# A graph network's last mixture of experts: the nodes' sums gathered at the end of the attention, the mixing a stage of its own

## The chip, the cores and the metric

The kernel runs on one core of a Trainium2 chip. The metric is the device time of one execution in microseconds (us). A time is the median of several executions, and the profile comes from one more execution of the same program.

## What is computed

The reference is a network over 12500 nodes (256 features) and 200000 edges: a graph layer, a routed mixture of eight experts, a second graph layer, and at the end a mixture of four experts whose gate is a graph attention. Only that end matters here:

```python
h = (x_flat @ W_gat).reshape(M, HEADS, NUM_EXPERTS)       # M = 12500, 4 heads, 4 experts
e = leaky_relu(a_src[src] + a_dst[dst])                    # over 131072 edges and the 12500 loops
ee = exp(e - e_max[dst])
alpha = ee / (segment_sum(ee, dst) + 1e-16)[dst]
agg = segment_sum(h[src] * alpha[:, :, None], dst).reshape(M, 16) + b_gat
scores = layernorm(agg).reshape(M, HEADS, NUM_EXPERTS).mean(1)
topk_s, topk_i = top_k(scores, 2)
w = softmax(topk_s)
for ei in range(4):
    g = where(topk_i == ei, w, 0).sum(-1)
    out = out + g[:, None] * (gelu(x @ W1[ei] + b1[ei]) @ W2[ei] + b2[ei])
return x + out
```

## The kernel before

Nodes lie in 98 tiles of 128 (`TILES`, P = 128). The program is a row of stages; a stage ends by clearing its semaphores and with a barrier of all engines (line 73), so nothing of the next stage begins before all of the one before has ended. Inside a stage each engine has an instruction stream of its own, written out by hand, and semaphores order them. The two stages at the end are `attend` and `mix_experts`.

`attend` does two things side by side. TensorE, ScalarE and VectorE compute all four experts for every node and SyncE stores their rows to `expert_rows` in HBM (a row of 4 x 256 numbers for each node). GpSimd gathers, in 1122 indirect DMAs of 128 rows each (line 1669), the attention's records, and VectorE runs segmented scans over them in 33 blocks; their running sums go to `attended` (`res`) in HBM. Every node's sums stand in one row of `attended`, the last of its segment; `last_i` holds for each node the number of that row (line 1915). After the last block a tail joins what runs over from one partition to the next: GpSimd gathers a row for each partition (line 1674), VectorE mends it, and GpSimd scatters it back (line 1676) and waits for that. Then the stage ends.

`mix_experts` then runs over the 98 tiles in 14 groups of seven (`GROUP`). Its parts:

- GpSimd gathers the nodes' sums, one indirect DMA for each tile into `nodes[:, t, :]` (lines 1994 and 1995), 98 in a row, with a semaphore for each block of 14 tiles.
- SyncE loads three small rows (line 2002), then three groups ahead (`YB` = 3): 896 KB of x into `rows` (line 2005) and 3584 KB of expert rows into `made` (line 2006). Then for each group it waits until the group is mixed, stores it (line 2012), waits for the store of the group before where the buffer of x needs that (`XB` = 4, line 2015), and loads the group three ahead.
- VectorE computes the gates in seven blocks of 14 tiles (`gates(m)`, lines 2060 to 2103): the sums divided by their weights, the layer norm, the mean over heads, the best two experts, their softmax. ScalarE gives the square root and the exponential (lines 2040 and 2042). The first block comes before the first tile; each further block stands in VectorE's order after the seventh tile of the block before (line 2110), ScalarE's part likewise (line 2047).
- For each tile ScalarE makes three diagonals, the identity scaled by the gates of experts 1 to 3 (line 2053). TensorE adds up in PSUM the identity times x (line 2030) and the three diagonals times the expert rows (line 2033). Each of these fp32 matmuls stands in the trace as two records. VectorE adds expert 0 times its gate and writes the result over x (line 2113). There are four sum buffers and four sets of diagonals (`R` = 4).

Of the kernel before, what the change touches and what calls it, by code (L numbers as in the profile page):

```python
# [8 lines left out]
P = 128  # L9
N, D = 12500, 256  # L10
TILES = -(-N // P)
NPAD = TILES * P
BUCKETS = TILES + 1
GROUP = 7
# [1583 lines left out]
def attend(nc, k, a, table, words, src, dst, fields, res, last_i, f, ys):  # L1598
# [15 lines left out]
    with Stage(nc) as s:  # L1614
# [5 lines left out]
        ends, base = s.sb("ends", [P, P], F32), s.sb("base", [P, 1], F32)  # L1620
# [35 lines left out]
        own, chain, freed, shifted, exped, made, run, based, ended, turned, tail_done, tail_turned, tail_exp, tail_exped, joined_done, carried, row_in, row_exp, row_exped, row_done, row_out = (  # L1656
            s.sem(n) for n in ("own", "chain", "freed", "shifted", "exped", "made", "run", "based", "ended", "turned", "tail_done", "tail_turned", "tail_exp",
                               "tail_exped", "joined_done", "carried", "row_in", "row_exp", "row_exped", "row_done", "row_out"))
        by_row = res[0:P * GREC, :].rearrange("(p c) w -> p c w", p=P)
        at = lambda index: bass.IndirectOffsetOnAxis(ap=index, axis=0)  # L1660
        with nc.Block() as block:
            @block.gpsimd
            def _(pool):
# [13 lines left out]
                pool.wait_ge(row_out, 16)  # L1677

# [285 lines left out]
def mix_experts(nc, k, a, res, last_i, x, ys, result):  # L1964
# [4 lines left out]
    W, T, E, M = HEADS * GEXP, TILES, GEXP, 2 * GROUP  # L1969
    S, TURNS = W + HEADS, TILES // M  # L1970
# [3 lines left out]
    with Stage(nc) as s:  # L1974
        nodes = s.sb("nodes", [P, T, GROWS], F32)
        v, sq = s.sb("v", [P, M, W], F32), s.sb("sq", [P, M, W], F32)
        rec = s.sb("rec", [P, M, HEADS], F32)
        row = [s.sb(f"row{n}", [P, W], F32) for n in range(3)]
        m1, m2, b, var = (s.sb(n, [P, M], F32) for n in ("m1", "m2", "b", "var"))
        sc, hot1, hot2, pick = (s.sb(n, [P, M, E], F32) for n in ("sc", "hot1", "hot2", "pick"))  # L1980
        order, gate = s.sb("order", [P, E], F32), s.sb("gate", [P, T, E], F32)
        rows = [s.sb(f"rows{n}", [P, GROUP, D], F32) for n in range(XB)]
        made = [s.sb(f"made{n}", [P, GROUP, E * D], F32) for n in range(YB)]
        diag = [s.sb(f"diag{n}", [P, E - 1, P], F32) for n in range(R)]
        sum_ps = [s.ps(f"sum_ps{n}", [P, 512]) for n in range(R)]
        x_in, y_in, sent = ([s.sem(f"{n}{h}") for h in range(c)] for n, c in (("x_in", XB), ("y_in", YB), ("sent", XB)))
        nodes_in = [s.sem(f"nodes_in{m}") for m in range(TURNS)]
        loaded, chain, var_done, std_done, gap_done, exped, gated, drawn, summed, mixed = (s.sem(n) for n in (
            "loaded", "chain", "var_done", "std_done", "gap_done", "exped", "gated", "drawn", "summed", "mixed"))
        with nc.Block() as block:  # L1990
            @block.gpsimd
            def _(pool):
                for t in range(T):
                    pool.indirect_dma_start(out=nodes[:, t, :], out_offset=None, in_=res,  # L1994
                                            in_offset=bass.IndirectOffsetOnAxis(ap=last_i[:, t:t + 1], axis=0)).then_inc(nodes_in[t // M], 16)
                for m in range(TURNS):
                    pool.wait_ge(nodes_in[m], M * 16)

# [21 lines left out]
            @block.tensor  # L2020
            def _(pe):
                for t in range(T):
                    g, j = t // GROUP, t % GROUP
                    if j == 0:
                        pe.wait_ge(x_in[g % XB], (g // XB + 1) * 16)
                        pe.wait_ge(y_in[g % YB], (g // YB + 1) * 16)
                    if t >= R:
                        pe.wait_ge(mixed, t - R + 1)
                    out = sum_ps[t % R][:, 0:D]
                    nc.tensor.matmul(out, k.ident[:, :], rows[g % XB][:, j, :], start=True, stop=False)  # L2030
                    pe.wait_ge(drawn, t + 1)
                    for n in range(1, E):
                        ins = nc.tensor.matmul(out, diag[t % R][:, n - 1, :], made[g % YB][:, j, n * D:(n + 1) * D], start=False, stop=n == E - 1)  # L2033
                    ins.then_inc(summed, 1)

            @block.scalar
            def _(act):
                def roots(m):
                    act.wait_ge(var_done, m + 1)
                    nc.scalar.activation(var[:, :], var[:, :], ACT.Sqrt, bias=k.eps[:, :]).then_inc(std_done, 1)  # L2040
                    act.wait_ge(gap_done, m + 1)
                    nc.scalar.activation(b[:, :], m2[:, :], ACT.Exp).then_inc(exped, 1)

                roots(0)
# [12 lines left out]
            def _(dve):  # L2057
                link = Chain(dve, chain)

                def gates(m):  # L2060
                    total, gate_m = nodes[:, m * M:(m + 1) * M, 0:S], gate[:, m * M:(m + 1) * M, :]
                    dve.wait_ge(nodes_in[m], M * 16)
                    link(nc.vector.tensor_scalar(rec[:, :, :], total[:, :, W:S], 1e-16, None, ALU.add))
                    link(nc.vector.reciprocal(rec[:, :, :], rec[:, :, :]))  # L2064
                    link(nc.vector.tensor_tensor(v[:, :, :].rearrange("p t (h e) -> p t h e", h=HEADS), total[:, :, 0:W].rearrange("p t (h e) -> p t h e", h=HEADS),
                                                 bc(rec[:, :, :], E, 3), ALU.mult))
                    link(nc.vector.tensor_tensor(v[:, :, :], v[:, :, :], bc(row[0][:, :], M, 1), ALU.add))

                    link(nc.vector.tensor_reduce(m1[:, :], v[:, :, :], AX.X, ALU.add))
                    link(nc.vector.tensor_scalar(m1[:, :], m1[:, :], 1.0 / W, None, ALU.mult))  # L2070
                    link(nc.vector.tensor_tensor(v[:, :, :], v[:, :, :], bc(m1[:, :], W), ALU.subtract))  # L2071
                    link(nc.vector.tensor_tensor(sq[:, :, :], v[:, :, :], v[:, :, :], ALU.mult))
                    link(nc.vector.tensor_reduce(var[:, :], sq[:, :, :], AX.X, ALU.add))
                    link(nc.vector.tensor_scalar(var[:, :], var[:, :], 1.0 / W, None, ALU.mult))
                    dve.sem_inc(var_done, 1)
                    dve.wait_ge(std_done, m + 1)
                    link(nc.vector.reciprocal(var[:, :], var[:, :]))
                    link(nc.vector.tensor_tensor(v[:, :, :], v[:, :, :], bc(var[:, :], W), ALU.mult))
                    link(nc.vector.tensor_tensor(v[:, :, :], v[:, :, :], bc(row[1][:, :], M, 1), ALU.mult))
                    link(nc.vector.tensor_tensor(v[:, :, :], v[:, :, :], bc(row[2][:, :], M, 1), ALU.add))  # L2080

                    link(nc.vector.tensor_reduce(sc[:, :, :], v[:, :, :].rearrange("p t (h e) -> p t e h", h=HEADS), AX.X, ALU.add))  # L2082
                    link(nc.vector.tensor_scalar(sc[:, :, :], sc[:, :, :], 1.0 / HEADS, None, ALU.mult))
                    for top, hot in ((m1, hot1), (m2, hot2)):
                        link(nc.vector.tensor_reduce(top[:, :], sc[:, :, :], AX.X, ALU.max))  # L2085

                        link(nc.vector.tensor_tensor(pick[:, :, :], sc[:, :, :], bc(top[:, :], E), ALU.is_equal))  # L2087
                        link(nc.vector.tensor_tensor(pick[:, :, :], pick[:, :, :], bc(order[:, :], M, 1), ALU.mult))  # L2088
                        link(nc.vector.tensor_reduce(b[:, :], pick[:, :, :], AX.X, ALU.max))  # L2089
                        link(nc.vector.tensor_tensor(hot[:, :, :], pick[:, :, :], bc(b[:, :], E), ALU.is_equal))  # L2090
                        if top is m1:
                            link(nc.vector.scalar_tensor_tensor(sc[:, :, :], hot[:, :, :], -1e30, sc[:, :, :], ALU.mult, ALU.add))

                    link(nc.vector.tensor_tensor(m2[:, :], m2[:, :], m1[:, :], ALU.subtract))
                    dve.sem_inc(gap_done, 1)
                    dve.wait_ge(exped, m + 1)
                    link(nc.vector.tensor_scalar(m1[:, :], b[:, :], 1.0, None, ALU.add))
                    link(nc.vector.reciprocal(m1[:, :], m1[:, :]))
                    link(nc.vector.tensor_tensor(b[:, :], b[:, :], m1[:, :], ALU.mult))
                    link(nc.vector.tensor_tensor(hot1[:, :, :], hot1[:, :, :], bc(m1[:, :], E), ALU.mult))  # L2100
# [145 lines left out]
```

## Time and profile before

| | us |
|---|---|
| median of three runs | 8375.09 (8365.04, 8375.09, 8848.36) |
| profiled execution | 8373.02 |
| its span, first to last instruction | 8371.3 |
| mean granted TensorE clock, share of full speed | 0.817 |

Busy over the span: TensorE 5659.1 us (68%), GpSimd 5109.6 (61%), VectorE 4710.2 (56%), ScalarE 3741.9 (45%). The stage of the mixing covers the last 291 us of the span. The profile names an instruction by the line, the engine, and out<-in by the program's names. PE is TensorE, PEld its weight load, DVE VectorE, ACT ScalarE, POOL GpSimd, SP SyncE; SPq is SyncE's queue, where a time is that of issuing a DMA, not of its data. In brackets stands how long the engine was idle before an instruction, and what ended that. Granted clock 1.0 is 2.4 GHz, 0.5 is 1.2 GHz.

### The profile page before, as it was taken

The page shows a single profiled execution, that of the slowest core. Times are in us where ns is not written, and L with a number is a line of the kernel's source. Part 1 is how long each engine was busy: PE and PEld are TensorE (multiplying, and loading weights), DVE is VectorE, ACT ScalarE, POOL GpSimd, SP SyncE. Part 2 cuts the span into 40 slices and gives each one's busy share as a digit, 9 for nine tenths or more (in the row PEclk, how much of TensorE's full clock was granted, in tenths as well). Part 3 has the DMA queues.
Part 4 walks back from the last instruction along what each step waited for, and adds up shares of the span by engine and source line. Part 5 has one row for each costly group of instructions (what it writes and reads, how often), then busy time and mean ns, then how long its engine had stood idle before and what let it go on. Part 6 is the DMA issues. An engine that isn't in the chain of part 4 may idle for free. (4 is left out here: it accounts for less than half of the span.)

```text
span 8371.3 us, 94076 instructions
## 1 busy us (share of the span) xinstructions
PE 5659.1 (68%) x21918; PEld 4429.8 (53%) x21918; DVE 4710.2 (56%) x8946; ACT 3741.9 (45%) x9836; POOL 5109.6 (61%) x4772
## 2 busy tenths in 40 slices
PE   5455555655557999954455655555555999999957
PEld 4344444444455666633344444444445888787846
DVE  5355556555576889837544444444566444444334
ACT  3466666666632222213366666666632222222224
POOL 2677777777732222214277777777744777777761
PEclk8677777777758999987677777777775999999978
DMA  4333434333331111125333333333326222222247
GB/s 143 92 112 112 115 113 115 113 101 102 100 108 59 51 41 51 41 63 159 113 104 104 103 103 103 104 104 104 101 74 189 61 60 59 57 55 59 62 131 270
DMA packets 534102, 818.15 MB, mean 98 GB/s; under 512 B 120051, under 2 KB 404840, under 8 KB 533384
## 3 DMA queue, kind: packets, MB, share of 16 engines
q0 software_dynamic: 200736, 454.79, 20.3%
q1 hardware_dynamic: 332844, 357.36, 13.3%
q8 instruction: 212, 3.47, 0.2%
q14 instruction: 310, 2.54, 0.1%
HBM read 606.86 MB, written 206.47 MB: 97 GB/s over the span
## 5 line engine op out<-in xcount | busy, mean ns | idle before, releaser
L784 PE MATMUL part<-rows,spread 128*128 x6656 | 2286.1, 518 | 1746.6 <-SPq L724 1563.5
L784 PEld LDWEIGHTS part<-rows,spread 128*128 128x128 f32 x6656 | 1755.6, 270 | 2274.7 <-issue 1908.8
L763 DVE TENSOR_TENSOR agg<-agg,part 128x256 f32 x3328 | 1403.5, 422 | 1877.4 <-PE part L784 1557.3
L746 POOL DMA_INDIRECT rows<-f,row x1568 | 1569.6, 1001 | 505.5 <-issue 477.4
L746 POOL DMA_INDIRECT rows<-h,row x1568 | 1530.5, 976 | 506.3 <-issue 477.3
L803 ACT ACTIVATE spread<-iota,place 128x128 f32<-128x128 f32 x3328 | 1016.9, 388 | 1619.2 <-PE part L784 1440.2
L1669 POOL DMA_INDIRECT rows<-gat,src x1122 | 1257.6, 1121 | 341.9 <-issue 341.9
L809 ACT ACTIVATE spread<-spread,weight 128x128 f32<-128x128 f32 x3328 | 1017.3, 388 | 13.7
L1744 PE MATMUL hid_ps<-ft,w 128*128 128x256 f32 x3136 | 739.1, 388 | 66.5 <-ACT hid L1801 51.2
L1754 PE MATMUL y_ps<-w,hid 128*128 128x256 f32 x3136 | 718.3, 383 | 0.0
L534 POOL COPY spare<-pay 128x1024 f32<-128x1024 f32 x105 | 222.3, 2117 | 785.6 <-DVE pay L521 505.6
L1801 ACT ACTIVATE hid<-hid_ps,b 128x256 f32<-128x256 f32 x784 | 322.9, 472 | 784.2 <-PE hid_ps L1744 783.4
L1744 PEld LDWEIGHTS hid_ps<-ft,w 128*128 128x128 f32 x3136 | 588.9, 193 | 150.9 <-ACT hid L1801 61.9
L1754 PEld LDWEIGHTS y_ps<-w,hid 128*128 128x128 f32 x3136 | 605.1, 193 | 84.7
L805 ACT ACTIVATE spread<-spread,ones 128x1024 f32<-128x1024 f32 x416 | 477.5, 1148 | 13.5
L1328 PE MATMUL y_ps<-w2s,hid 128*128 128x256 f32 x2048 | 476.3, 386 | 0.0
L1313 PE MATMUL hid_ps<-xt,w1s 128*128 128x512 f32 x1024 | 448.0, 594 | 3.3 <-DMA b2s<-in_L_ffn_b 3.3
L1888 DVE TENSOR_TENSOR y<-y_ps,b 128x512 f32<-128x512 f32 x196 | 135.3, 690 | 555.2 <-PE y_ps L1754 554.6
L1328 PEld LDWEIGHTS y_ps<-w2s,hid 128*128 128x128 f32 x2048 | 378.8, 190 | 88.5 <-issue 32.2
L515 DVE TENSOR_TENSOR key<-key 128x1024 f32<-128x1024 f32 (+1 forms) x342 | 414.1, 1211 | 5.9
L516 DVE TENSOR_TENSOR key<-key 128x1024 f32<-128x1024 f32 (+1 forms) x342 | 337.7, 987 | 11.8
L1349 ACT ACTIVATE hid<-hid_ps,b1s 128x512 f32<-128x512 f32 x256 | 175.9, 687 | 336.1 <-PE hid_ps L1313 336.1
(375 smaller groups left out, 6245.0 us busy)
## 6 DMA issues: line engine op xcount, KB each, us to landing
x<-x SPq DMA_DIRECT2D x56, 896.0 KB, 8.5
expert_rows<-y SPq DMA_DIRECT2D x196, 256.0 KB
made<-expert_rows SPq DMA_DIRECT2D x14, 3584.0 KB, 17.5
rows<-f,row POOLq DMA_INDIRECT x1568, 2.8
rows<-h,row POOLq DMA_INDIRECT x1568, 2.8
rows<-gat,src POOLq DMA_INDIRECT x1122
xbuf<-zero SPq DMA_DIRECT2D x128, 128.0 KB
x<-xbuf SPq DMA_DIRECT2D x32, 512.0 KB
```

What stands on the lines that cost most here:

```text
L515: link(nc.vector.tensor_tensor(b[:, :, 0, :], a[:, :, 0, :], a[:, :, 1, :], ALU.min))
L746: pool.indirect_dma_start(out=rows[:, u, :], out_offset=None, in_=table, in_offset=bass.IndirectOffsetOnAxis(ap=q.row[:, c:c + 1], axis=0) ...
L763: nc.vector.tensor_tensor(sum_t, sum_t, part[:, p % NB, 0:D], ALU.add).then_inc(added, 1)
L784: nc.tensor.matmul(part[:, p % NB, 0:D], spread[:, p % (2 * BANKS), :], row_p, start=True, stop=True).then_inc(multiplied, 1)
L803: nc.scalar.activation(spread[:, p % (2 * BANKS), :], k.iota[:, :], ACT.Square, bias=q.place[:, p:p + 1]).then_inc(squared, 1)
L805: nc.scalar.activation(spread[:, h, :], spread[:, h, :], ACT.Relu, scale=-1.0, bias=k.ones[:, 0:1]).then_inc(marked, 1)
L809: nc.scalar.activation(spread[:, p % (2 * BANKS), :], spread[:, p % (2 * BANKS), :], ACT.Copy, scale=q.weight[:, p:p + 1]).then_inc(spread ...
L1313: ins = nc.tensor.matmul(hid_ps[h % HB][:, :], w1s[n][:, c, fc * P:(fc + 1) * P], xt[g % 2][:, c, :], start=c == 0, stop=c == 1)
L1328: ins = nc.tensor.matmul(out, hid[g % 2][:, fc, q * P:(q + 1) * P], w2s[n][:, fc, :], start=False, stop=fc == FC - 1)
L1669: pool.indirect_dma_start(out=rows[b % 3][:, j, :], out_offset=None, in_=table, in_offset=at(src[:, b * B + j:b * B + j + 1])).then_inc(ga ...
L1744: ins = nc.tensor.matmul(hid_ps[m % 3][:, c, :], w1[:, e, d, fc * P:(fc + 1) * P], ft[k2 % 2][:, d, :], start=d == 0, stop=d == 1)
L1754: ins = nc.tensor.matmul(y_ps[n % 2][:, q, :], hid[n % 3][:, fc, q * P:(q + 1) * P], w2[:, n % GEXP, fc, :], start=fc == 0, stop=fc == FC - 1)
```

## The change

The 98 gathers move from GpSimd's part of `mix_experts` to the end of its part of `attend`, behind the wait for the scatter, with one wait for all of them; `nodes` becomes a buffer that outlives the stage, and `last_i` one of `attend` alone. In `mix_experts` the gates are computed in one block for all 98 tiles, ahead of the first; the division is split into four operations, one for each head. For each tile ScalarE makes two diagonals, of experts 2 and 3, TensorE adds up the identity times x and these two, and VectorE adds experts 0 and 1 in two operations, the second of which waits for the first (`taken`); TensorE's wait for a free sum buffer is on the first. The order of SyncE's loads and stores, their sizes and the buffers for them stay. The change is described as weighing with VectorE and ScalarE and without TensorE; what TensorE keeps is seen in the diff.

```diff
-def attend(nc, k, a, table, words, src, dst, fields, res, last_i, f, ys):
+def attend(nc, k, a, table, words, src, dst, fields, res, nodes, f, ys):
...
                 pool.indirect_dma_start(out=res, out_offset=at(spot_i[:, 0:1]), in_=fixed[:, :], in_offset=None).then_inc(row_out, 16)
                 pool.wait_ge(row_out, 16)
+                for t in range(TILES):
+                    pool.indirect_dma_start(out=nodes[:, t, :], out_offset=None, in_=res, in_offset=at(last_i[:, t:t + 1])).then_inc(nodes_in, 16)
+                pool.wait_ge(nodes_in, TILES * 16)
...
-def mix_experts(nc, k, a, res, last_i, x, ys, result):
+def mix_experts(nc, k, a, total, x, ys, result):
...
-        v, sq = s.sb("v", [P, M, W], F32), s.sb("sq", [P, M, W], F32)
+        v, sq = s.sb("v", [P, T, W], F32), s.sb("sq", [P, T, W], F32)
...
-            @block.gpsimd
-            def _(pool):
-                for t in range(T):
-                    pool.indirect_dma_start(out=nodes[:, t, :], out_offset=None, in_=res,
-                                            in_offset=bass.IndirectOffsetOnAxis(ap=last_i[:, t:t + 1], axis=0)).then_inc(nodes_in[t // M], 16)
-                for m in range(TURNS):
-                    pool.wait_ge(nodes_in[m], M * 16)
-
...
                     if t >= R:
-                        pe.wait_ge(mixed, t - R + 1)
+                        pe.wait_ge(taken, t - R + 1)
                     out = sum_ps[t % R][:, 0:D]
                     nc.tensor.matmul(out, k.ident[:, :], rows[g % XB][:, j, :], start=True, stop=False)
                     pe.wait_ge(drawn, t + 1)
-                    for n in range(1, E):
-                        ins = nc.tensor.matmul(out, diag[t % R][:, n - 1, :], made[g % YB][:, j, n * D:(n + 1) * D], start=False, stop=n == E - 1)
+                    for n in range(2):
+                        ins = nc.tensor.matmul(out, diag[t % R][:, n, :], made[g % YB][:, j, (n + 2) * D:(n + 3) * D], start=False, stop=n == 1)
                     ins.then_inc(summed, 1)
...
                 for t in range(T):
-                    m = t // M
-                    if t % M == GROUP and m + 1 < TURNS:
-                        roots(m + 1)
-                    act.wait_ge(gated, m + 1)
                     if t >= R:
                         act.wait_ge(summed, t - R + 1)
-                    for n in range(1, E):
-                        ins = nc.scalar.activation(diag[t % R][:, n - 1, :], k.ident[:, :], ACT.Copy, scale=gate[:, t, n:n + 1])
+                    for n in range(2):
+                        ins = nc.scalar.activation(diag[t % R][:, n, :], k.ident[:, :], ACT.Copy, scale=gate[:, t, n + 2:n + 3])
                     ins.then_inc(drawn, 1)
...
-                    link(nc.vector.tensor_tensor(v[:, :, :].rearrange("p t (h e) -> p t h e", h=HEADS), total[:, :, 0:W].rearrange("p t (h e) -> p t h e", h=HEADS),
-                                                 bc(rec[:, :, :], E, 3), ALU.mult))
+                for j in range(HEADS):
+                    link(nc.vector.tensor_tensor(v[:, :, j * E:(j + 1) * E], total[:, :, j * E:(j + 1) * E], bc(rec[:, :, j], E), ALU.mult))
...
                 for t in range(T):
                     g, j = t // GROUP, t % GROUP
-                    if t % M == GROUP and t // M + 1 < TURNS:
-                        gates(t // M + 1)
+                    whole, y = rows[g % XB][:, j, :], made[g % YB]
                     dve.wait_ge(summed, t + 1)
-                    nc.vector.scalar_tensor_tensor(rows[g % XB][:, j, :], made[g % YB][:, j, 0:D], gate[:, t, 0:1], sum_ps[t % R][:, 0:D],
-                                                   ALU.mult, ALU.add).then_inc(mixed, 1)
+                    nc.vector.scalar_tensor_tensor(whole, y[:, j, 0:D], gate[:, t, 0:1], sum_ps[t % R][:, 0:D], ALU.mult, ALU.add).then_inc(taken, 1)
+                    dve.wait_ge(taken, t + 1)
+                    nc.vector.scalar_tensor_tensor(whole, y[:, j, D:2 * D], gate[:, t, 1:2], whole, ALU.mult, ALU.add).then_inc(mixed, 1)
```

## Rows read from the trace of the kernel before

**Rows 1.** The page's first line.

```profile
span 8371.3 us, 94076 instructions
```

**Rows 2.** Timeline from the attention's end: start us, us, engine, line, operation [idle before].

```profile
8068.41 1.01 POOL L1676 DMA_INDIRECT attended<-fixed,spot_i  x1 [4.89 <-DVEq L1961]
8080.22 0.34 SPq L2002 DMA_DIRECT2D row<-in_L_ffn_b_gat  x1
...
8084.36 0.17 DVE L2106 TENSOR_SCALAR order<-iota 128x4 f32<-128x4 f32 x1 [16.29 <-DMA row<-in_L_ffn_ln_beta]
...
8102.75 0.35 DVE L2063 TENSOR_SCALAR rec<-nodes 128x56 f32<-128x56 f32 x1 [18.22 <-DMA nodes<-attended,last_i]
...
8114.12 0.22 DVE L2102 TENSOR_TENSOR gate<-hot,hot 128x56 f32<-128x56 f32 x1
```

**Rows 3.** DMA issues after 8060 us: count, us from issue to landing.

```profile
attended<-fixed,spot_i POOLq DMA_INDIRECT x1, 2.2
```

**Rows 4.** Timeline: a store of SyncE, and VectorE's last mixing operation.

```profile
8229.06 0.38 SPq L2012 DMA_DIRECT2D out_x<-rows  x1
...
8365.05 0.48 DVE L2113 SCALAR_TENSOR_TENSOR rows<-made,gate,sum_ps 128x256 f32<-128x256 f32 x1 [1.25 <-PE sum_ps L2033]
```

**Rows 5.** Chain of waits around the first pause of the mixing: start us, us, what.

```profile
8126.49 1.29 PE sum_ps L2033 x6
8128.22 1.31 PE sum_ps L2033 x6
8140.65 2.93 PE sum_ps L2033 x6
```

**Rows 6.** By stretches: length, busy (count) of PE, PEld, DVE, ACT, POOL; clock, DMA share, GB/s.

```profile
8115.00:8120.00 5.00, 4.54 (x11) 3.68 (x12) 0.48 (x1) 4.02 (x14) 3.78 (x5) 0.52 1.03 389
8120.00:8125.00 5.00, 5.00 (x25) 4.41 (x24) 1.44 (x3) 3.25 (x7) 3.78 (x5) 1.00 0.38 119
...
8207.00:8220.00 13.00, 5.54 (x16) 4.55 (x17) 6.99 (x28) 6.32 (x19) 0.00 (x0) 0.61 1.05 394
8234.00:8257.00 23.00, 12.38 (x47) 10.23 (x46) 11.83 (x40) 8.36 (x22) 0.00 (x0) 0.78 1.05 398
...
8255.00:8260.00 5.00, 5.00 (x22) 4.29 (x21) 1.06 (x3) 2.60 (x9) 0.00 (x0) 0.87 0.84 329
```

**Rows 7.** Groups of instructions, 8080 to 8372 us: shapes, count | busy us, mean ns | idle before.

```profile
L2053 ACT ACTIVATE diag<-ident,gate 128x128 f32<-128x128 f32 x294 | 94.3, 390 | 56.4 <-PE sum_ps L2033 54.9 <-DVEq L2103 1.5
L1994 POOL DMA_INDIRECT nodes<-attended,last_i x98 | 92.6, 945 | 41.0 <-issue 29.6 <-POOLq L73 11.5
...
L2113 DVE SCALAR_TENSOR_TENSOR rows<-made,gate,sum_ps 128x256 f32<-128x256 f32 x98 | 47.1, 480 | 137.3 <-PE sum_ps L2033 137.3
...
L2082 DVE TENSOR_REDUCE sc<-v 128x56 f32<-128x224 f32 x7 | 3.8, 544 | 0.2
L2064 DVE RECIPROCAL rec<-rec 128x56 f32<-128x56 f32 x7 | 3.5, 503 | 0.2
...
L2085 DVE TENSOR_REDUCE m<-sc 128x14 f32<-128x56 f32 x14 | 3.0, 211 | 0.5
...
L2067 DVE TENSOR_TENSOR v<-v,row 128x224 f32<-128x224 f32 x7 | 2.7, 392 | 0.2
...
L2098 DVE RECIPROCAL m<-m 128x14 f32<-128x14 f32 x7 | 1.7, 242 | 0.2
```

**Rows 8.** The page's costliest groups: the attention's gathers.

```profile
L1669 POOL DMA_INDIRECT rows<-gat,src x1122 | 1257.6, 1121 | 341.9 <-issue 341.9
```

More of the change, by code:

```diff
@@ L1619, in attend @@
         fix_i, spot_i = s.sb("fix_i", [P, 1], I32), s.sb("spot_i", [P, 1], I32)
-        ends, base = s.sb("ends", [P, P], F32), s.sb("base", [P, 1], F32)
+        ends, base, last_i = s.sb("ends", [P, P], F32), s.sb("base", [P, 1], F32), s.sb("last_i", [P, TILES], I32)
         begun = s.sb("begun", [P, GROWS], F32)
@@ L1655, in attend @@
         spared = s.sem("spared")
-        own, chain, freed, shifted, exped, made, run, based, ended, turned, tail_done, tail_turned, tail_exp, tail_exped, joined_done, carried, row_in, row_exp, row_exped, row_done, row_out = (
+        own, chain, freed, shifted, exped, made, run, based, ended, turned, tail_done, tail_turned, tail_exp, tail_exped, joined_done, carried, row_in, row_exp, row_exped, row_done, row_out, nodes_in = (
             s.sem(n) for n in ("own", "chain", "freed", "shifted", "exped", "made", "run", "based", "ended", "turned", "tail_done", "tail_turned", "tail_exp",
-                               "tail_exped", "joined_done", "carried", "row_in", "row_exp", "row_exped", "row_done", "row_out"))
+                               "tail_exped", "joined_done", "carried", "row_in", "row_exp", "row_exped", "row_done", "row_out", "nodes_in"))
         by_row = res[0:P * GREC, :].rearrange("(p c) w -> p c w", p=P)
@@ L1974, in mix_experts @@
     with Stage(nc) as s:
-        nodes = s.sb("nodes", [P, T, GROWS], F32)
-        v, sq = s.sb("v", [P, M, W], F32), s.sb("sq", [P, M, W], F32)
-        rec = s.sb("rec", [P, M, HEADS], F32)
+        v, sq = s.sb("v", [P, T, W], F32), s.sb("sq", [P, T, W], F32)
+        rec = s.sb("rec", [P, T, HEADS], F32)
         row = [s.sb(f"row{n}", [P, W], F32) for n in range(3)]
-        m1, m2, b, var = (s.sb(n, [P, M], F32) for n in ("m1", "m2", "b", "var"))
-        sc, hot1, hot2, pick = (s.sb(n, [P, M, E], F32) for n in ("sc", "hot1", "hot2", "pick"))
@@ L1981, in mix_experts @@
-        order, gate = s.sb("order", [P, E], F32), s.sb("gate", [P, T, E], F32)
+        m1, m2, b, var = (s.sb(n, [P, T], F32) for n in ("m1", "m2", "b", "var"))
+        sc, hot1, hot2, pick = (s.sb(n, [P, T, E], F32) for n in ("sc", "hot1", "hot2", "pick"))
+        order = s.sb("order", [P, E], F32)
+        loaded, chain, var_done, std_done, gap_done, exped = (s.sem(n) for n in (
+            "loaded", "chain", "var_done", "std_done", "gap_done", "exped"))
+        gate = s.sb("gate", [P, T, E], F32)
@@ L1982, in mix_experts @@
         rows = [s.sb(f"rows{n}", [P, GROUP, D], F32) for n in range(XB)]
         made = [s.sb(f"made{n}", [P, GROUP, E * D], F32) for n in range(YB)]
-        diag = [s.sb(f"diag{n}", [P, E - 1, P], F32) for n in range(R)]
+        diag = [s.sb(f"diag{n}", [P, 2, P], F32) for n in range(R)]
         sum_ps = [s.ps(f"sum_ps{n}", [P, 512]) for n in range(R)]
-        x_in, y_in, sent = ([s.sem(f"{n}{h}") for h in range(c)] for n, c in (("x_in", XB), ("y_in", YB), ("sent", XB)))
-        nodes_in = [s.sem(f"nodes_in{m}") for m in range(TURNS)]
@@ L1988, in mix_experts @@
-        loaded, chain, var_done, std_done, gap_done, exped, gated, drawn, summed, mixed = (s.sem(n) for n in (
-            "loaded", "chain", "var_done", "std_done", "gap_done", "exped", "gated", "drawn", "summed", "mixed"))
+        x_in, y_in, sent = ([s.sem(f"{n}{h}") for h in range(b)] for n, b in (("x_in", XB), ("y_in", YB), ("sent", XB)))
+        gated, drawn, summed, taken, mixed = (s.sem(n) for n in ("gated", "drawn", "summed", "taken", "mixed"))
         with nc.Block() as block:
-            @block.gpsimd
-            def _(pool):
-                for t in range(T):
-                    pool.indirect_dma_start(out=nodes[:, t, :], out_offset=None, in_=res,
-                                            in_offset=bass.IndirectOffsetOnAxis(ap=last_i[:, t:t + 1], axis=0)).then_inc(nodes_in[t // M], 16)
-                for m in range(TURNS):
-                    pool.wait_ge(nodes_in[m], M * 16)
@@ L2037, in _ @@
             def _(act):
[L2038 to L2044, printed above, removed]
+                act.wait_ge(var_done, 1)
+                nc.scalar.activation(var[:, :], var[:, :], ACT.Sqrt, bias=k.eps[:, :]).then_inc(std_done, 1)
+                act.wait_ge(gap_done, 1)
+                nc.scalar.activation(b[:, :], m2[:, :], ACT.Exp).then_inc(exped, 1)
+                act.wait_ge(gated, 1)
                 for t in range(T):
-                    m = t // M
-                    if t % M == GROUP and m + 1 < TURNS:
-                        roots(m + 1)
-                    act.wait_ge(gated, m + 1)
                     if t >= R:
                         act.wait_ge(summed, t - R + 1)
-                    for n in range(1, E):
-                        ins = nc.scalar.activation(diag[t % R][:, n - 1, :], k.ident[:, :], ACT.Copy, scale=gate[:, t, n:n + 1])
+                    for n in range(2):
+                        ins = nc.scalar.activation(diag[t % R][:, n, :], k.ident[:, :], ACT.Copy, scale=gate[:, t, n + 2:n + 3])
                     ins.then_inc(drawn, 1)
@@ L2058, in _ @@
                 link = Chain(dve, chain)
[L2060 to L2064, printed above, removed]
-                    link(nc.vector.tensor_tensor(v[:, :, :].rearrange("p t (h e) -> p t h e", h=HEADS), total[:, :, 0:W].rearrange("p t (h e) -> p t h e", h=HEADS),
-                                                 bc(rec[:, :, :], E, 3), ALU.mult))
[L2067 to L2100, printed above, removed]
-                    link(nc.vector.tensor_tensor(hot2[:, :, :], hot2[:, :, :], bc(b[:, :], E), ALU.mult))
-                    link(nc.vector.tensor_tensor(gate_m, hot1[:, :, :], hot2[:, :, :], ALU.add))
-                    dve.sem_inc(gated, 1)
@@ L2105, in _ @@
-                dve.wait_ge(loaded, 48)
-                link(nc.vector.tensor_scalar(order[:, :], k.iota[:, 0:E], -1.0, float(E), ALU.mult, ALU.add))
-                gates(0)
+                dve.wait_ge(loaded, 48)
+                link(nc.vector.tensor_scalar(rec[:, :, :], total[:, :, W:W + HEADS], 1e-16, None, ALU.add))
+                link(nc.vector.reciprocal(rec[:, :, :], rec[:, :, :]))
+                for j in range(HEADS):
+                    link(nc.vector.tensor_tensor(v[:, :, j * E:(j + 1) * E], total[:, :, j * E:(j + 1) * E], bc(rec[:, :, j], E), ALU.mult))
@@ new lines, in _ @@
+                link(nc.vector.tensor_tensor(v[:, :, :], v[:, :, :], bc(row[0][:, :], T, 1), ALU.add))
+                link(nc.vector.tensor_reduce(m1[:, :], v[:, :, :], AX.X, ALU.add))
+                link(nc.vector.tensor_scalar(m1[:, :], m1[:, :], 1.0 / W, None, ALU.mult))
+                link(nc.vector.tensor_tensor(v[:, :, :], v[:, :, :], bc(m1[:, :], W), ALU.subtract))
+                link(nc.vector.tensor_tensor(sq[:, :, :], v[:, :, :], v[:, :, :], ALU.mult))
+                link(nc.vector.tensor_reduce(var[:, :], sq[:, :, :], AX.X, ALU.add))
@@ new lines, in _ @@
+                link(nc.vector.tensor_scalar(var[:, :], var[:, :], 1.0 / W, None, ALU.mult))
+                dve.sem_inc(var_done, 1)
+                dve.wait_ge(std_done, 1)
+                link(nc.vector.reciprocal(var[:, :], var[:, :]))
+                link(nc.vector.tensor_tensor(v[:, :, :], v[:, :, :], bc(var[:, :], W), ALU.mult))
+                link(nc.vector.tensor_tensor(v[:, :, :], v[:, :, :], bc(row[1][:, :], T, 1), ALU.mult))
+                link(nc.vector.tensor_tensor(v[:, :, :], v[:, :, :], bc(row[2][:, :], T, 1), ALU.add))
@@ new lines, in _ @@
+                link(nc.vector.tensor_reduce(sc[:, :, :], v[:, :, :].rearrange("p t (h e) -> p t e h", h=HEADS), AX.X, ALU.add))
+                link(nc.vector.tensor_scalar(sc[:, :, :], sc[:, :, :], 1.0 / HEADS, None, ALU.mult))
+                link(nc.vector.tensor_scalar(order[:, :], k.iota[:, 0:E], -1.0, float(E), ALU.mult, ALU.add))
+                for m, hot in ((m1, hot1), (m2, hot2)):
+                    link(nc.vector.tensor_reduce(m[:, :], sc[:, :, :], AX.X, ALU.max))
+                    link(nc.vector.tensor_tensor(pick[:, :, :], sc[:, :, :], bc(m[:, :], E), ALU.is_equal))
+                    link(nc.vector.tensor_tensor(pick[:, :, :], pick[:, :, :], bc(order[:, :], T, 1), ALU.mult))
+                    link(nc.vector.tensor_reduce(b[:, :], pick[:, :, :], AX.X, ALU.max))
+                    link(nc.vector.tensor_tensor(hot[:, :, :], pick[:, :, :], bc(b[:, :], E), ALU.is_equal))
+                    if m is m1:
+                        link(nc.vector.scalar_tensor_tensor(sc[:, :, :], hot[:, :, :], -1e30, sc[:, :, :], ALU.mult, ALU.add))
@@ new lines, in _ @@
+                link(nc.vector.tensor_tensor(m2[:, :], m2[:, :], m1[:, :], ALU.subtract))
+                dve.sem_inc(gap_done, 1)
+                dve.wait_ge(exped, 1)
+                link(nc.vector.tensor_scalar(m1[:, :], b[:, :], 1.0, None, ALU.add))
+                link(nc.vector.reciprocal(m1[:, :], m1[:, :]))
+                link(nc.vector.tensor_tensor(b[:, :], b[:, :], m1[:, :], ALU.mult))
+                link(nc.vector.tensor_tensor(hot1[:, :, :], hot1[:, :, :], bc(m1[:, :], E), ALU.mult))
@@ L2108, in _ @@
+                link(nc.vector.tensor_tensor(hot2[:, :, :], hot2[:, :, :], bc(b[:, :], E), ALU.mult))
+                link(nc.vector.tensor_tensor(gate[:, :, :], hot1[:, :, :], hot2[:, :, :], ALU.add))
+                dve.sem_inc(gated, 1)
                 for t in range(T):
                     g, j = t // GROUP, t % GROUP
-                    if t % M == GROUP and t // M + 1 < TURNS:
-                        gates(t // M + 1)
+                    whole, y = rows[g % XB][:, j, :], made[g % YB]
@@ L2206, in program @@
                 words, src, dst = s.sb("words", [P, GREC], I32), s.sb("src", [P, GREC], I32), s.sb("dst", [P, 1], I32)
-                last_i = s.sb("last_i", [P, TILES], I32)
+                nodes = s.sb("nodes", [P, TILES, GROWS], F32)
                 attention_table(nc, k, a, heads, table, words_g, words, src, dst, fields)
                 ys = scratch("expert_rows", [NPAD, GEXP * D], F32)
-                attend(nc, k, a, table, words, src, dst, fields, res, last_i, f3, ys)
-                mix_experts(nc, k, a, res, last_i, x3, ys, out)
+                attend(nc, k, a, table, words, src, dst, fields, res, nodes, f3, ys)
+                mix_experts(nc, k, a, nodes[:, :, 0:W + HEADS], x3, ys, out)
 def kernel(**inputs):
```

3 lines of the change are left out of this document (1 added, 2 removed).

## The prediction

> **What bounds the kernel now.** I read the page first, then the chain of waits, then the timeline around the two stages that the diff touches, then a table by stretches of time, then the groups of instructions. The span is 8371.3 us [rows 1] and the profiled execution took 8373.02 us, so 1.7 us lie around the span; the three runs shown have a median of 8375.09, 2.1 us above it. I do the sum against the profiled execution and add the difference to the median.
>
> Only the end of the span can change. The attention ends with one scatter of GpSimd at 8068.41, which lands 2.2 us after it is issued [rows 2, 3]; then come the stage's exit and barrier, and SyncE issues the mixing's first load at 8080.22 [rows 2]. From there to the last mixing operation of VectorE at 8365.05, 0.48 us long, are 285.3 us [rows 2, 4].
>
> In those 285.3 us two things alternate. While tiles are mixed, TensorE sets the pace: the chain of waits steps from 8126.49 to 8128.22, 1.73 us a tile [rows 5], and that is eight matmul records (two for the identity's, six for three experts' diagonals) of 0.216 us each. And the gates of the next 14 tiles are computed in VectorE's order between two tiles: TensorE stops when the last step of a block ends at 8129.53 and starts again at 8140.65, 11.1 us later [rows 5]. There are seven blocks of gates, the first one open (8102.75 to 8114.34, 11.6 us [rows 2]) and six in such pauses. 98 tiles x 1.73 are 169 us; the rest is the start and the pauses.
>
> The transfers do not decide today, but they are not far off. A group of seven tiles moves 3584 KB of expert rows, 896 KB of x and 896 KB of output, 5.505 MB. In the two stretches where loads run without a gap the core moves 394 and 398 GB/s with the DMA share at its top [rows 6], so a group costs 5.505 / 0.397 = 13.9 us of DMA. Two groups now take 14 x 1.73 + 12.9 = 37 us, against 27.8 us of DMA.
>
> **The gathers.** 98 gathers leave the mixing, where GpSimd issued them beside everything else, and stand in the attention's end behind the wait for the scatter. Nothing is left there to hide them: every other engine already waits at the stage's barrier, and VectorE, TensorE, ScalarE and SyncE's nine first DMAs of the mixing all start behind it. Their issue is 92.6 us busy and 29.6 us between them, 122.2 us, or 1.247 each [rows 7]. The last one's landing adds about 1.3 us to that (2.2 from its start [rows 3], of which 0.94 is its issue). Cost: 123.5 us, all on the path. From above, the same kind of instruction took 1121 ns beside VectorE's scans, with 0.30 between [rows 8]: 98 x 1.425 = 139.7, 17.5 us more. I take the lower, since VectorE stands still there. The exit itself, 8070.6 to 8080.2, stays. So the mixing starts at 8080.22 + 123.5 = 8203.7; call this S.
>
> **The gates.** They are now computed once, for 98 tiles instead of 14, ahead of the first tile. No row shows these shapes, so I scale. Copies of an operation at 56 and 224 elements a partition cost 0.211 (the maximum) and 0.392 us (the addition of the bias) [rows 7]: about 0.16 plus 1.04 ns an element. Eight operations over 1568 elements then cost 1.79 each, 14.3 us; the division, split by head, four of 392, 2.3; sixteen others over 392, 0.57 each, 9.1; the mean over heads, 0.544 now [rows 7], 2.9; reciprocals rise from 0.242 at 14 to 0.503 at 56 elements [rows 7], 6.2 ns an element, so 2.6 for 392 and 0.76 twice for 98; six small ones 1.5; gaps and two round trips through ScalarE some 2. Sum: 36 us. Bounds: 11.6 if size cost nothing, 81 if each block cost what it costs today. VectorE can begin when the three small rows are in, 4.1 us after S as now (8084.36 [rows 2]), since it no longer waits for gathers. So the gates end at S + 40.1, and two ScalarE diagonals of 0.39 [rows 7] later TensorE starts, at S + 40.9. ScalarE's tables are loaded once instead of seven times, beside VectorE. The first three groups, 13.8 MB, need some 35 us from S + 4, so their loading hides behind the gates.
>
> **A tile.** The words of the change say that TensorE is out of the weighing; in the diff it is not. It keeps the identity and the diagonals of experts 2 and 3, and loses one matmul, two of eight records: 6 x 0.216 = 1.294 us a tile. ScalarE falls to two diagonals, under 0.8. VectorE gets a second operation over 256 elements, which I price like the first, 0.48 [rows 7]: with the wait between them some 1.06 us a tile. Its wait for `taken` holds back only the next tile's two; TensorE gets its sum buffer back after the first. So VectorE lies beside TensorE, by 0.2 us a tile; beyond 1.99 us a tile (13.9 / 7) it would decide.
>
> Seven tiles of TensorE are now 9.1 us, against 13.9 us of DMA. With the pauses gone the transfers have nothing to wait for but themselves. Hence the step that I expect to matter: the mixing turns from TensorE's pace to that of the DMA.
>
> **The sum of the mixing.** TensorE starts at S + 40.9 at the lower clock level: the same six records took 2.93 us after a pause and 1.29 later [rows 5], the granted clock being 0.52 and then 1.00 [rows 6] (1.2 and 2.4 GHz). That costs 2.2 us once. The first group is mixed after 9.1 + 2.2 + 1.0 (VectorE) = S + 53. All three buffers were full until then, so DMA was idle; now the first store and the fourth load go out. In the trace two groups' transfers, the first issued at 8229.06, are done at about 8259.0 (a share of 0.84 in the stretch from 8255 [rows 4, 6]); 29.9 us less 27.8 is 2.2 us to get going. From S + 55.2, eleven groups at 13.9 are 152.9 us: the last group is in at S + 208.1. It is mixed in 9.1 + 1 (part of it at the lower clock) + 1 us, and from the last operation's end (8365.53) to the span's end (8371.3) it is 5.8 us today [rows 1, 4]: S + 225. That is 8203.7 + 225 = 8428.7, a span longer by 57.4 us. In short: the gathers bring 123.5 us onto the path, and the mixing gives back 285.3 - 219.2 = 66.1. Own time 8430.4; against the median 8375.1 + 57.4 = 8432.
>
> Can the DMA hold 397 GB/s for so long? What the queue does between groups is the open part. SyncE issues group g's store, then waits for the store of group g - 1, then loads group g + 3. By the order of issue that older store lies ahead of group g + 2's load, so one group's load is still queued when the wait ends, and the DMA doesn't run dry. If it did each time, 11 x 2.2 = 24 us come on top.
>
> The Trainium skill ("DMA: Bandwidth & Descriptors", in the section on where 436 GB/s comes from) has transfers between HBM and SBUF bound by the HBM side at about 358 GB/s a core. By that figure a group is 15.4 us and the result 16 us later, an estimate of 8448 from that page of the skill; the trace's stretches at 394 and 398 [rows 6] do not agree with it, so I stay with the trace.
>
> **Rivals.**
> *The transfers stay hidden* and TensorE sets the pace: S + 40.9 + 98 x 1.294 + 2.2 + 1 + 5.8 = S + 177, so 9 us longer, 8384. Against it: that needs 5.5 MB in 9.1 us, 605 GB/s, and the two full stretches have 394 and 398 [rows 6]. For it: only that less may have to be moved at the end than I count. 0.06.
> *The DMA runs dry at each group*, 2.2 us or more each: 8456. For it: a store that waits behind loads, and SyncE's in-order wait. 0.09.
> *Loads and mixing take turns* (the slow side): the store that SyncE waits for lands only after everything issued before it, so that a load starts when nothing else is queued and TensorE then waits for all of it: 2.2 + 13.9 + 9.1 + 2.2 + 1.0 = 28.4 us a group, S + 53 + 11 x 28.4 + 5.8 = S + 371, 203 us longer, 8579. It is slower by over 2% from 10 us more a group than I reckon with, that is from 23.9. Against it: three buffers of expert rows, and the order of the queue above. 0.04.
> *TensorE stays at the lower clock.* After a pause of 11.1 us it does the same work in 2.93 instead of 1.29 us [rows 5]. With waits of nearly 5 us in each group it might not recover: 98 x 2.59 = 254 us, S + 301, 134 us longer, 8509. The Trainium skill ("TensorE: Matmul & The Clock Gate", in the section on HAM oscillation) describes this: a loop whose short bursts of matmuls wait for DMA starts every burst at the lower clock. Against it: at 1.00 within 5 us of work here [rows 6], and a group that starts low and recovers still ends within 13.9 us. 0.04.
> *The change does not do what it says* is so already: with TensorE left in each tile, 0.43 us a tile is all that it is spared, and my sum counts only that.
>
> **Numbers.** The forecast has 0.77 and lies at 8432. Its unknown costs: the gates from -19 (at 11.6 us, where the loads themselves would then hold the start) to +45, the gathers up to +17.5, dry spells up to +24. Not all go one way; 8400 to 8490 leaves out, below, the case of hidden transfers and, above, turns and the lower clock. Two per cent, about what a measurement of this kernel can tell from no change, is 167 us: only taking turns reaches it, and the tail of the lower clock. Faster by over 2% 0.01, within 0.94, slower 0.05.
>
> **What would show it.** In the profile after: 98 gathers at 1.25 us ahead of the barrier with all else idle, and the mixing's first load near 8204; one block of gates of some 36 us; six matmul records a tile in 1.29 us; TensorE waiting for expert rows in each group from about the fourth; DMA share at its top and near 397 GB/s over 150 us; issues of expert rows 13.9 us apart. Tiles at 1.3 us to the end with no wait for loads, or a DMA share with a hole in every group, would prove the step on the DMA wrong, and a first load much before 8190 the one on the gathers.

## The result and the profile after

The changed kernel takes 8429.0 us (median of ten executions), the kernel before 8368.7 beside it: a ratio of 1.0073, 95% interval 1.0063 to 1.0083. It is 60 us slower, within 2%. One execution of the kernel before, 8848.36 us, is a slow one and is left out of the ratio. The profiled execution of the changed kernel took 8435.56 us, with this first line on its page.

```profile
span 8433.8 us, 93342 instructions
```

The timeline of the changed kernel from the attention's end to TensorE's start in the mixing (start us, us, engine, line, operation, idle before) answers to [rows 2].

```profile
8069.99 1.01 POOL L1676 DMA_INDIRECT attended<-fixed,spot_i  x1 [4.89 <-DVEq L1964]
8072.42 0.97 POOL L1679 DMA_INDIRECT nodes<-attended,last_i  x1 [1.41 <-DMA attended<-fixed,spot_i]
...
8193.53 0.94 POOL L1679 DMA_INDIRECT nodes<-attended,last_i  x1 [0.30 <-issue]
8205.36 0.35 SPq L1996 DMA_DIRECT2D row<-in_L_ffn_b_gat  x1
...
8209.29 0.36 DVE L2048 TENSOR_SCALAR rec<-nodes 128x392 f32<-128x392 f32 x1 [139.63 <-DMA row<-in_L_ffn_ln_beta]
...
8244.45 0.57 DVE L2088 TENSOR_TENSOR gate<-hot,hot 128x392 f32<-128x392 f32 x1
...
8245.86 2.08 PE L2027 MATMUL sum_ps<-made,diag 128*128 128x256 f32 x4 [23.26 <-ACT diag L2041]
...
8257.94 0.38 SPq L2006 DMA_DIRECT2D out_x<-rows  x1
```

From the scatter to SyncE's first load there were 8080.22 - 8068.41 = 11.8 us [rows 2]; now there are 135.4, 123.6 more. VectorE stands idle for 139.63 us ahead of its first gate operation: nothing runs beside the gathers. Then comes one block of gates, 8209.29 to 8245.02, 35.7 us, and the first store 52.6 us after the first load.

The same kernel by stretches (length, busy and count of PE, PEld, DVE, ACT, POOL; granted clock, DMA share, GB/s; to be read beside [rows 6]): the gap before the first store, the long middle, and two neighbouring pieces of it.

```profile
8243.00:8259.00 16.00, 13.14 (x51) 11.26 (x52) 9.43 (x20) 7.99 (x24) 0.00 (x0) 0.78 0.05 17
...
8262.00:8395.00 133.00, 107.47 (x427) 89.60 (x426) 68.57 (x142) 49.22 (x142) 0.00 (x0) 0.88 1.05 397
...
8345.00:8350.00 5.00, 4.33 (x12) 3.54 (x13) 0.97 (x2) 0.69 (x2) 0.00 (x0) 0.66 1.07 392
8350.00:8355.00 5.00, 5.00 (x25) 4.38 (x24) 3.75 (x8) 2.77 (x8) 0.00 (x0) 1.00 1.03 413
```

Through 133 us the DMA share is at its top and the core moves 397 GB/s; the engines follow it. The chain of waits at the end of the changed kernel (start us, us, what) shows how a group looks now, beside [rows 5].

```profile
8396.98 0.86 PE sum_ps L2027 x4
8397.84 3.01 issue
8400.85 1.19 PE sum_ps L2024 x2
8402.04 1.71 PE sum_ps L2027 x4
8411.59 3.05 issue
8414.65 1.19 PE sum_ps L2024 x2
8415.84 1.71 PE sum_ps L2027 x4
8418.40 1.71 PE sum_ps L2027 x4
```

TensorE starts a group at 8400.85 and the next at 8414.65, 13.8 us apart: the DMA's pace for 5.5 MB, not the 9.1 us of seven tiles. Between groups it stops for some 3 us. The chain calls that "issue" and names no releaser; the third experiment shows what it is. After such a stop the group starts at the lower clock: 1.71 us for the four records that take 0.86 later.

From the first load to the span's end the mixing takes 8433.8 - 8205.4 = 228.4 us, before 8371.3 - 8080.2 = 291.1 [rows 1, 2]. So 123.6 us came onto the path and 62.7 went; 1.6 us more lie ahead of both, in stages that the change doesn't touch.

### The profile page after: what moved, and what is told of

The parts are those of the page before. It is cut to its first block and busy times, and to the rows that moved or that the text cites. A ratio compares the mean times of both kernels' runs of the same rounds, so it can differ in the third digit from the quotient of the medians.

```text
span 8433.8 us, 93342 instructions
## 1 busy us (share of the span) xinstructions
PE 5620.3 (67%) x21722; PEld 4391.7 (52%) x21722; DVE 4724.8 (56%) x8843; ACT 3698.3 (44%) x9714; POOL 5112.0 (61%) x4772
## 5 line engine op out<-in xcount | busy, mean ns | idle before, releaser
L516 DVE TENSOR_TENSOR key<-key 128x1024 f32<-128x1024 f32 (+1 forms) x342 | 337.8, 988 | 11.8
```

## The experiments

Stages ahead of the mixing end up to 10 us earlier or later from one execution to the next (the mixing's first load comes between 8073.8 and 8084.5 in profiles of kernels with the same stages before it). So beside the medians I give the mixing's length in the profile, from SyncE's first load to the span's end: 291.1 us before, 228.4 changed.

The kernel before was timed again beside the experiments. Its median was 8368.7 us beside the changed kernel and 8371.4 or 8374.1 beside the others, so a distance from the changed kernel is taken from the two ratios and not from the two medians. The intervals of the ratios leave such a distance open by some 15 us either way; the mixing's length is the finer measure, though each comes from one execution.

**The weighing alone**, on the kernel before.

```diff
...
-                    for n in range(1, E):
-                        ins = nc.tensor.matmul(out, diag[t % R][:, n - 1, :], made[g % YB][:, j, n * D:(n + 1) * D], start=False, stop=n == E - 1)
+                    for n in range(2):
+                        ins = nc.tensor.matmul(out, diag[t % R][:, n, :], made[g % YB][:, j, (n + 2) * D:(n + 3) * D], start=False, stop=n == 1)
...
+                    dve.wait_ge(taken, t + 1)
+                    nc.vector.scalar_tensor_tensor(whole, y[:, j, D:2 * D], gate[:, t, 1:2], whole, ALU.mult, ALU.add).then_inc(mixed, 1)
```

> The kernel before with the change's weighing alone (two diagonals, VectorE adds experts 0 and 1); gathers and gates stay where they were. Theory: TensorE's tile falls from 1.73 to 1.29 us and the six pauses for gates stay, so 14 tiles take 18.1 + 12.9 = 31.0 us, still above the DMA's 27.8 for two groups; 98 x 0.43 = 42 us shorter than before, about 8327. Rival (the transfers hold the mixing already, or VectorE's second operation sets the pace): no more than 10 us shorter, above 8358.

Measured: 8324.3 us against 8371.4, ratio 0.9946 (0.9930 to 0.9963), 47 us shorter; the mixing 247.5, 43.6 shorter than before. The theory holds. TensorE's seven waits for gates, the one at the start and the six pauses between tiles, add up to 81.0 us in the kernel before, and they are all still there (engine, line, waited for, us, times, longest):

```profile
PE sum_ps L2033 <- ACT diag L2053: 82.1, 7, 16.7
```

**The weighing undone**, in the changed kernel (the same lines the other way round).

> The changed kernel with the weighing of before (three diagonals, one VectorE operation); gathers at the attention's end and one block of gates stay. Theory: seven tiles are 12.1 us of TensorE against 13.9 us of DMA, so the transfers hide the longer tiles in all groups but the first and the last: 8429 + 2 x 3.0 = 8435. Rival (TensorE, with its starts at the lower clock, sets the pace of the changed kernel's mixing): 98 x 0.43 = 42 us longer, 8471.

Measured: 8433.3 us, ratio 1.0074 (1.0057 to 1.0091), by the ratios 1 us above the changed kernel; the mixing 230.7, 2.3 longer. The theory holds and its rival's 42 us fall. TensorE's waits at a group's start show where a part of the longer tiles went. In the changed kernel:

```profile
PE sum_ps L2024 <- issue: 31.5, 10, 6.0
```

and with three diagonals:

```profile
PE sum_ps L2024 <- issue: 10.8, 7, 1.8
```

That is 20.7 of the 42 us that the third diagonals add at the full clock. The rest is the clock. Over the 133 us in which the changed kernel has a granted clock of 0.88 there now stands 1.00:

```profile
8262.00:8395.00 133.00, 125.11 (x575) 108.65 (x574) 34.32 (x72) 70.38 (x215) 0.00 (x0) 1.00 1.05 398
```

With waits of 1.8 us at most TensorE stays there, so its records are short: its busy time in the mixing grows by 22.6 us only, from 181.9 to 204.5. The lighter weighing is thus worth 47 us where TensorE holds the mixing, and where the DMA holds it next to nothing: half of what it takes from TensorE is lost again to the lower clock, and the rest turns into waits.

**Half of the expert rows**, in the changed kernel.

```diff
...
-                    sp.dma_start(made[g % YB][:, :, :], yv[g, :, :, :]).then_inc(y_in[g % YB], 16)
+                    sp.dma_start(made[g % YB][:, :, :], yv[g, :, :, 0:2 * D]).then_inc(y_in[g % YB], 16)
...
```

> The changed kernel with half of the expert rows loaded: experts 0 and 1 only, which also stand in for experts 2 and 3 in TensorE's matmuls; the instructions of the engines stay. A group then moves 3.67 MB, 9.2 us of DMA, as much as TensorE's 9.1. Theory (the DMA sets the pace): the mixing falls to TensorE's, 11 groups x (13.9 - 9.4) = 50 us shorter, 8380 to 8392. Rivals: TensorE's lower clock after each wait or VectorE's chain of two operations set the pace: no change, 8420 or more.

Measured: 8383.2 us, ratio to before 1.0014 (1.0004 to 1.0023), by the ratios 49 us below the changed kernel; the mixing 178.8, 49.6 shorter. The kernel leaves out the rows of experts 2 and 3; no engine's instruction was taken away, only bytes. TensorE's waits at a group's start are gone but for 1.3 us, and with them the lower clock; the table of waits and a stretch by columns as above:

```profile
PE sum_ps L2024 <- issue: 1.3, 5, 0.3
```

```profile
8262.00:8360.00 98.00, 96.94 (x446) 84.02 (x446) 71.56 (x149) 51.40 (x149) 0.00 (x0) 1.00 1.07 383
```

So the waits called "issue" were for the transfers, of which a group's expert rows are issued last, and neither the lower clock nor VectorE's two operations held the changed kernel. At 383 GB/s and a DMA share of 1.07 the two are level here, as the expectation had it (9.2 against 9.1 us a group).

**A fourth buffer**, in the changed kernel.

```diff
...
-    XB, YB, R = 4, 3, 4
+    XB, YB, R = 5, 4, 4
...
```

> The changed kernel with four buffers of expert rows instead of three and five of x instead of four (three small tables of the attention are given back before the mixing to make room). Theory: in the changed kernel the DMA idles some 15 us between the third group's landing and the first store; a fourth group loaded there takes 13.9 us off the DMA's path: 8415. Rival (something else than the DMA holds the end): no change, 8425 or more.

Measured: 8419.6 us, ratio 1.0057 (1.0041 to 1.0074), by the ratios 13 us below the changed kernel; the mixing 212.9, 15.5 shorter. The theory's 13.9 hold: the mixing lasts 227.9 to 230.7 us in the four profiles with three buffers and all of the bytes, so its 15 us are clear, though the intervals of the ratios overlap. The gap before the first store is filled (0.05 and 17 GB/s above):

```profile
8243.00:8259.00 16.00, 14.41 (x57) 12.40 (x58) 9.19 (x20) 8.70 (x26) 0.00 (x0) 0.82 0.81 301
```

**Fourteen gathers**, in the changed kernel.

```diff
...
-                for t in range(TILES):
+                for t in range(2 * GROUP):
                     pool.indirect_dma_start(out=nodes[:, t, :], out_offset=None, in_=res, in_offset=at(last_i[:, t:t + 1])).then_inc(nodes_in, 16)
...
```

> The changed kernel with 14 of the 98 gathers at the attention's end; the other nodes' sums are left out (set to 1 at the attention's start, hidden there). Theory: all of the gathers' issue is on the path, so 84 x 1.247 = 105 us shorter than the changed kernel, about 8324. Rival (part of the gathers' time was lost behind the stage's exit anyway, or another wait takes its place): less than 90 us shorter, above 8339.

Measured: 8328.5 us, ratio to before 0.9945 (0.9929 to 0.9960), by the ratios 107 us below the changed kernel. From the scatter to the mixing's first load it took 29.0 us against 135.4, which is 106.4, with the mixing all but unchanged at 227.9. The kernel leaves out the sums of the other 84 tiles. The theory holds: all of the gathers' issue is on the path.

**More buffers of x**, in the changed kernel.

```diff
-    XB, YB, R = 4, 3, 4
+    XB, YB, R = 6, 3, 4
```

> The changed kernel with six buffers of x instead of four, so that SyncE's wait ahead of a load is for the store of three groups earlier. Theory: the DMA never runs dry, since a whole group's load is still queued when that wait ends; no change, 8429 within 4 us. Rival (the DMA runs dry at each group while SyncE waits for the store of the group before): up to 24 us shorter, 8405 to 8420.

Measured: ratio 1.0075 (1.0061 to 1.0089), the changed kernel's own; the mixing 228.5 against 228.4. SyncE's waits for the older store, in the changed kernel,

```profile
SPq L1999 <- DMA out_x<-rows: 5.0, 9, 0.7
```

are gone here, and nothing came of it, since the DMA's share was at its top throughout. The rival of a DMA that runs dry falls.

**Gates in pieces**, on the kernel before: a `yield` behind every three or four steps of a block, and one piece behind each tile.

```diff
...
-                    if t % M == GROUP and t // M + 1 < TURNS:
-                        gates(t // M + 1)
...
+                    if t % M == 0 and t // M + 1 < TURNS:
+                        pieces = gates(t // M + 1)
+                    next(pieces, None)
```

> The kernel before with one edit: the six further blocks of gates are cut into pieces of some 1 to 1.5 us, one behind each tile's last operation on VectorE, ScalarE's square root and exponential moved to where they are ready; three diagonals, gathers in the mixing. Theory: the pauses go, VectorE has room beside TensorE's 1.73 us, and the DMA at 13.9 us a group takes over as in the changed kernel, without the 123 us of gathers: first store near 8130, then 2.2 + 11 x 13.9 + 12 + 1 + 6, some 8304. Rival (the pieces hold up each tile on VectorE's order instead of in one pause, so that the same 11.6 us a block stay on the path): 8350 or more.

Measured: 8317.1 us against 8374.1, ratio 0.9929 (0.9914 to 0.9944). The pauses went and the rival with them, but it is 13 us more than I expected. About 4 are the later start of the mixing in the profiled execution (8084.28); the mixing itself took 231.7 us, some 8 more than the 223.9 that the expectation makes it (8304.1 - 8080.2). By stretches:

```profile
8140.00:8205.00 65.00, 60.93 (x274) 52.76 (x273) 37.16 (x113) 39.87 (x113) 49.18 (x52) 0.97 1.05 381
8215.00:8295.00 80.00, 71.82 (x321) 61.43 (x320) 39.15 (x120) 46.25 (x130) 0.00 (x0) 0.98 1.05 401
```

While the gathers run beside the loads the core moves 381 GB/s, and 401 once they have ended, some 0.7 us a group. And TensorE starts the last group but one at the lower clock after a wait of 2.35 us (8283.61, two tiles with 1.93 us for six records that take 1.29) and goes from it to the last group without a wait. How the 8 us divide was not taken apart.

**Pieces and a fourth buffer.**

> The kernel before with the gates in pieces and also four buffers of expert rows and five of x. Theory: the DMA then has no idle stretch from the mixing's start to the last load; 73.4 MB at 0.395 MB/us are 186 us from about 8086, then the last group and its store, 19 us: 8291. Rival (the fourth buffer only moves the wait, as the DMA was not idle there): the same as with three buffers, about 8304.

Measured: 8293.2 us, ratio 0.9906 (0.9890 to 0.9921), the fastest of all, 24 below the kernel with three buffers, timed beside the same runs. That the median meets the estimate is partly luck: in the profiled execution the mixing started early, at 8073.77, and its length of 217.4 us is 7 above what I had reckoned, but 14.3 below the three buffers' 231.7, as a group less on the DMA's path should be.

**The change's weighing in that kernel.**

> The kernel with gates in pieces and a fourth buffer, and the change's weighing in it (two diagonals, two VectorE operations a tile). Theory: the DMA sets the pace there too, so a shorter tile on TensorE is worth only what lies behind the last loads, two groups at 3 us each: 6 us below the kernel with three diagonals, some 8287. Rival: VectorE, with 1.06 us of mixing and 0.83 us of gates a tile, has too little room beside the DMA's 1.99 us and holds the tiles up: 8297 or more.

Measured: 8300.2 us, ratio 0.9908 (0.9891 to 0.9924), executions from 8290.8 to 8305.8; the mixing 219.6, 2 longer instead of 6 shorter. The theory's 6 us are not there. TensorE waits for VectorE, which with three diagonals doesn't appear among its waits in this stretch (8130 to 8275):

```profile
PE sum_ps L2030 <- DVE rows L2129: 16.0, 24, 1.0
```

Two things in the traces bear on the 6 us. The first store leaves 52.6 us after the first load, against 50.6 with three diagonals: VectorE mixes the first group's last tiles behind pieces of the next gates, and TensorE's last group begins 201.6 us after the first load against 198.7. And the two groups at the end take 12.1 and 11.0 us of TensorE, not 9.1 each, since both run in part at the lower clock; with three diagonals they keep the full clock and take 12.3 each. So the theory left out VectorE and, at the end, the clock. Whether the kernel is slower than the one with three diagonals is not clear of the spread.

## Why the prediction was right

*The gathers.* 123.5 us was forecast from the row of the same gathers [rows 7] and 123.6 measured. The price beside VectorE's scans [rows 8] was not paid: with all else idle one took 0.944 us.

*The gates.* 36 us forecast, 35.7 measured. The scaling by elements holds in its large terms, in the groups of the changed kernel (shapes, count | busy us, mean ns):

```profile
L2096 DVE SCALAR_TENSOR_TENSOR rows<-made,gate,rows 128x256 f32<-128x256 f32 x98 | 47.5, 485 | 3.5
...
L2067 DVE TENSOR_REDUCE sc<-v 128x392 f32<-128x1568 f32 x1 | 2.9, 2923 | 0.0
L2049 DVE RECIPROCAL rec<-rec 128x392 f32<-128x392 f32 x1 | 2.6, 2604 | 0.0
...
L2052 DVE TENSOR_TENSOR v<-v,row 128x1568 f32<-128x1568 f32 x1 | 1.8, 1792 | 0.0
```

2.9, 2.6 and 1.79 were reckoned; VectorE's second operation in a tile, priced at 0.48, took 0.485.

*A tile.* 6 x 0.216 us of TensorE, as forecast: whole tiles follow at 1.29 us where the rows are in.

*The pace.* The step that mattered, that the mixing goes over to the DMA, held: 397 GB/s was forecast, and 397 measured over 133 us. Half of the bytes took the bound away; a third more work on TensorE did not move it. The 358 GB/s a core of the Trainium skill ("DMA: Bandwidth & Descriptors", the section on where 436 GB/s comes from) would have made it 16 us more, an estimate from that page. The measured 397 GB/s, with one core at work, do not agree with it.

*What was off.* The mixing took 228.4 us instead of 225. The first store came at 52.6 (53) and TensorE's last group began 209.3 us after the first load (208.1), but it was done in 13.4 us (11.1): I had given it 1 us for the lower clock, and its first two tiles and more ran at that. I had also put TensorE's waits near 5 us a group; they are about 3, because each group starts at the lower clock and so lasts longer. The Trainium skill ("TensorE: Matmul & The Clock Gate", the section on HAM oscillation) describes a loop that waits for transfers and starts every burst of matmuls at the lower clock. The rows agree for the changed kernel, 1.71 against 0.86 us after waits of 2.5 us and more; with three diagonals and waits of 1.8 us at most the groups start at the full clock.

*Luck.* The forecast of 8432 lies 3 us from the measured 8429.0, which is partly luck: I counted from a median of 8375.1, and the ten executions of the kernel before have 8368.7. As differences, 57 us were forecast and 60 measured.

*The rivals.* The lower clock fell as a rival, since every group recovers within the DMA's time; its price is the end of the last group. Hidden transfers and a slow TensorE fell with the second and third experiments, a DMA that runs dry and the taking of turns with the buffers of x.

## What to carry to other kernels

An edit is worth what it takes from the engine that ends last in that stage of that kernel: the lighter weighing is worth 47 us beside the pauses and hardly any once the transfers hold the stage. Before a pause is removed, set the bytes of a stage against its engines' work; here they were 13.9 against 12.1 us a group, so the next bound was known before it bound. And work that is moved ahead of a barrier, where all else waits, loses all of its cover: the gathers were better left beside the mixing, and the gates cut into pieces there, than both collected in front of it (8317 us and, with a fourth buffer, 8293, against 8429).

## What the runs showed of the hardware

After waits of 2.5 to 6.0 us at a group's start TensorE began the next group at 1.2 GHz (1.71 against 0.86 us for the same records); with three diagonals, after waits of 1.8 us at most, it went on at 2.4 GHz, and the granted clock over the same 133 us was 1.00 instead of 0.88. So here, where the DMA holds the stage, less work on TensorE came with a lower clock.

With GpSimd's small gathers beside its large loads the core moved 381 GB/s, and 401 in the same kernel after the last gather; with a fourth buffer it is 379 and 401. Gathers alone move some 10 GB/s (8190 to 8195 in the changed kernel). That they cause the difference is argued from where it ends; no run took them away.
